# A third one-hot stage, paced weight loads and bursts of three rounds in a pairwise-interaction kernel

### What is the reference?

```python
B, F, E = (512, 32, 64)                      # 32 tables of 1000 to 125000 rows
e = jnp.stack([tbl_0[ids[:, 0]], ..., tbl_31[ids[:, 31]]], axis=1)
row_idx, col_idx = np.triu_indices(32, k=1)  # 496 pairs
p, q = e[:, row_idx, :], e[:, col_idx, :]
z = jnp.einsum('bpe,fpe,bpf->bp', p, kernel, q)     # kernel: 64 x 496 x 64
h = jnp.concatenate([z, dense_ctx], axis=1)         # 512 x 512
h = jnp.maximum(h @ W_top1 + b_top1, 0.0)
h = jnp.maximum(h @ W_top2 + b_top2, 0.0)           # 512 x 256
y = h @ W_top3
```

### Which lines change?

Stage 2 becomes a third hot stage and the ring of one-hot matrices shrinks from four pairs to three. Tables are now issued from ACT's queue and all ids from SP's; three chunks of weights instead of five are issued early, and each later chunk waits until the blocks before the chunk two ahead of it are done. The warm-up has 17 matmuls instead of 24. A burst has three rounds, the sums after a burst take every pending round but the last one of the burst, a sum may follow a turn, and turns that should have landed are placed before and after the sums. The model's constants change with it.

```diff
-RING = 4
-
-HOT_STAGES = (0, 1)
+RING = 3
+
+HOT_STAGES = (0, 1, 2)
...
-EARLY_CHUNKS = 5
-
-
-LOOKUP_US, LANDS_US, FIRST_LOOKUP_US = 5.0, 1.8, 3.3
-FIRST_HOT_US, HOT_STAGE_US = 8.4, 7.1
+EARLY_CHUNKS = 3
+CHUNKS_AHEAD = 2
+
+
+LOOKUP_US, LANDS_US, FIRST_LOOKUP_US = 5.1, 2.2, 3.3
+FIRST_HOT_US, HOT_STAGE_US = 7.0, 6.9
 TURN_US, COPY_US = 0.6, 0.8
 BLOCK_US, SUM_US, SWITCH_US, PRODUCT_US = 0.86, 0.86, 0.1, 1.15
-FIRST_WARM = 24
-BURST = 2
+FIRST_WARM = 17
+BURST = 3
...
     for g, parts in enumerate(all_rounds):
         for n, _ in parts:
             while needs(block[n]) not in turned:
-                while pending and max(pe, product[all_rounds[pending[0]][-1][0]]) + SUM_US <= landed[todo[0]]:
+                while len(pending) > 1 and max(pe, product[all_rounds[pending[0]][-1][0]]) + SUM_US <= landed[todo[0]]:
                     add_sum()
                 turn()
+                if needs(block[n]) in turned and pending and product[all_rounds[pending[0]][-1][0]] <= pe:
+                    add_sum()
             steps.append(("block", n))
...
         if g % BURST == BURST - 1 and g + 1 < len(all_rounds):
+            while todo and landed[todo[0]] <= pe:
+                turn()
             pe += SWITCH_US
-            while pending and pending[0] <= g - BURST:
+            while pending:
                 add_sum()
-            while todo and landed[todo[0]] <= pe + 0.2:
+            while todo and landed[todo[0]] <= pe:
                 turn()
             pe += SWITCH_US
         pending.append(g)
...
-            def load_table(h):
-                t = tables[order[2 * HOT_STAGES[h // 2] + h % 2]].rearrange("(p c) e -> p c e", c=HOT_CHUNKS)
-                sp.dma_start(t_raw[0:112, h, :, :], t[0:112]).then_inc(t_in[h], 16)
-                sp.dma_start(t_raw[112:HOT_ROWS, h, :, :], t[112:HOT_ROWS]).then_inc(t_in[h], 16)
-
...
-            load_hot_ids(0)
-            load_hot_ids(1)
-            load_table(0)
-            load_table(1)
-            load_hot_ids(2)
-            load_hot_ids(3)
-            load_table(2)
-            load_table(3)
+            for h in range(2 * len(HOT_STAGES)):
+                load_hot_ids(h)
             for c in range(EARLY_CHUNKS):
                 load_chunk(c)

-            sp.wait_ge(turned, 3)
             for c in range(EARLY_CHUNKS, chunks):
+                sp.wait_ge(u_ready, edges[c - CHUNKS_AHEAD])
                 load_chunk(c)
...
         @block_ctx.scalar
         def _(act):
+            def load_table(h):
+                t = tables[order[2 * HOT_STAGES[h // 2] + h % 2]].rearrange("(p c) e -> p c e", c=HOT_CHUNKS)
+                act.dma_start(t_raw[0:112, h, :, :], t[0:112]).then_inc(t_in[h], 16)
+                act.dma_start(t_raw[112:HOT_ROWS, h, :, :], t[112:HOT_ROWS]).then_inc(t_in[h], 16)
+
+            for h in range(2 * len(HOT_STAGES)):
+                load_table(h)
             act.dma_start(ident[:, :], ident_d).then_inc(const_in, 16)
```

### Where does the old version spend its time?

The page is one execution under the profiler, slowest core; times in us unless marked ns, Lnnn a source line. Parts: engine busy times, 40 slices in busy tenths (PEclk is TensorE's granted clock), DMA queues, the critical chain, the costliest instruction groups (busy, mean ns, idle before and its releaser), DMA issues.

```text
span 247.4 us, 3085 instructions
## 1 busy us (share of the span) xinstructions
PE 231.5 (94%) x1216; PEld 81.8 (33%) x1216; DVE 163.0 (66%) x169; ACT 17.4 (7%) x28; POOL 111.4 (45%) x116
## 2 busy tenths in 40 slices
PE   8998449889889899999999999999999999999995
PEld 3343113332323333333323333333333323334341
DVE  0992607547669777877797778788888888770000
ACT  2001000000000000000001000000000000000132
POOL 4887777777777777777777770000000000000000
PEclk9999956999999999999999999999999999999999
DMA  5991899311111111111111110000000000000000
GB/s 166 308 401 38 321 399 388 82 30 28 27 25 25 25 34 27 29 27 27 27 29 27 27 31 5 0 0 3 0 0 3 0 0 3 0 0 3 0 0 0
DMA packets 7853, 15.85 MB, mean 64 GB/s; under 512 B 2968, under 2 KB 3356, under 8 KB 7712
## 3 DMA queue, kind: packets, MB, share of 16 engines
q1 hardware_dynamic: 3968, 11.88, 13.1%
q0 software_dynamic: 3584, 3.68, 7.7%
q10 hardware_dynamic: 288, 0.10, 0.2%
HBM read 15.65 MB, written 0.00 MB: 63 GB/s over the span
## 4 chain that ended last, share of the span: by engine, by line
PE 80%; POOL 8%; issue 5%; DMA 3%; DVE 2%; ACT 1%; DVEq 0%
PE u_ps L469 42%; PE z_ps L484 23%; POOL gathered L360 8%; PE t_ps L451 3%; PE u_ps L304 3%; PE u_ps L466 3%; DMA gathered<-in_tbl,ids_sb 3%; PE u_ps L496 2%; PE t_ps L304 1%; DVE prod L416 1%; PE u_ps L490 1%; DMA ids_sb<-in_ids 1%; PE u_ps L470 1%; ACT factor L372 1%; PE u_ps L500 1%
## 5 line engine op out<-in xcount | busy, mean ns | idle before, releaser
L416 DVE TENSOR_TENSOR prod<-u_ps,factor 128x1024 f32<-128x1024 f32 x120 | 139.0, 1218 | 41.4 <-PE u_ps L470 41.3
L360 POOL DMA_INDIRECT gathered<-in_tbl,ids_sb x112 | 111.2, 993 | 36.7 <-issue 33.8
L469 PE MATMUL u_ps<-factor,k_sb 64*128 64x512 f32 x240 | 115.2, 615 | 4.4 <-ACT factor L372 2.7
L470 PE MATMUL u_ps<-factor,k_sb 64*128 64x512 f32 x240 | 115.4, 616 | 0.0
L469 PEld LDWEIGHTS u_ps<-factor,k_sb 64*128 64x128 f32 x240 | 41.9, 189 | 69.8 <-issue 66.1
L484 PE MATMUL z_ps<-prod,sel_sb 128*32 128x512 f32 x496 | 59.6, 598 | 0.3 <-DVE prod L416 0.3
L470 PEld LDWEIGHTS u_ps<-factor,k_sb 64*128 64x128 f32 x240 | 41.2, 189 | 0.0
L484 PEld LDWEIGHTS z_ps<-prod,sel_sb 128*32 128x32 f32 x496 | 12.9, 109 | 42.8 <-issue 21.4
L399 DVE TENSOR_SCALAR h_sb<-hot_ids,hot_rows 128x512 f32<-128x512 int32 x32 | 13.0, 484 | 5.5 <-DMA hot_ids<-in_hot_ids 5.5
L372 ACT COPY factor<-t_ps 128x512 f32<-128x512 f32 x13 | 7.6, 586 | 116.9 <-PE t_ps L451 116.9
L451 PE MATMUL t_ps<-ident,gathered 128*128 128x128 f32 x52 | 9.0, 298 | 5.6 <-DMA gathered<-in_tbl,ids_sb 5.6
(11 more groups left out here) (28 smaller groups left out, 33.8 us busy)
## 6 DMA issues: line engine op xcount, KB each, us to landing
k_sb<-in_kern SPq DMA_DIRECT2D x4, 768.0 KB, 10.6
k_sb<-in_kern SPq DMA_DIRECT2D x4, 736.0 KB, 7.5
gathered<-in_tbl,ids_sb POOLq DMA_INDIRECT x112, 2.5
hot_ids<-in_hot_ids SPq DMA_DIRECT2D x4, 256.0 KB, 4.3
w_sb<-in_w SPq DMA_DIRECT2D x1, 1024.0 KB
t_raw<-in_tbl SPq DMA_DIRECT2D x4, 224.0 KB
k_sb<-in_kern SPq DMA_DIRECT2D x1, 704.0 KB, 13.3
k_sb<-in_kern SPq DMA_DIRECT2D x1, 512.0 KB, 14.0
```

What stands on the lines that cost most here:

```text
L360: pool.indirect_dma_start(gathered[:, d % XG, t, h * E:(h + 1) * E], None, tables[f], bass.IndirectOffsetOnAxis(ap=ids_sb[:, t, f:f + 1], ...
L416: dve.tensor_tensor(prod[:, g % TS, s:s + 2, :], u[:, :, :], factor[:, m:m + 1, :].to_broadcast([P, 2, B]), ALU.mult).then_inc(prod_ready, 1)
L469: pe.matmul(u[:, 0, :], k[0:E, :], factor[0:E, J, :], start=True, stop=True)
L470: last = pe.matmul(u[:, 1, :], k[E:P, :], factor[E:P, J, :], start=True, stop=True)
```

### What were the times without the change?

| what | before |
| --- | --- |
| time, median of 3 runs | 247.79 us (245.49 to 248.22) |
| profiled execution: its own time, its span | 249.22 us, 247.4 us |
| PE busy | 231.5 us (94%) |
| DVE busy | 163.0 us (66%) |
| POOL busy, 112 indirect transfers | 111.4 us (45%) |
| chain that ended last, share of PE | 80% |
| chain, shares of POOL, "issue" and DMA | 8%, 5%, 3% |
| starts of the second and third block of one burst | 170.98 us, 171.84 us |
| PE idle in 40 to 90 us | 3.9 us of 50 |

### Did it help?

The kernel now needs 0.8% more time.

The changed kernel takes 249.32 us (median of 19 runs, 248.09 to 251.73); the kernel before, measured beside it, 248.04 us (19 runs). The ratio is 1.008, 95% interval 1.0055 to 1.0105: slower by 0.8%, where 242 us was forecast. The profiled execution of the changed kernel took 251.73 us, with a span of 249.9 us; PE is busy for 239.4 us of it, 96%, against 231.5 us.

A forecast was written before the change was run, and what follows sets the result against it. PE was taken to bound the kernel almost everywhere; -11 - 3.5 - 1 + 6.3 - 3.5 + 8 = -4.7 us gave 243 from 247.8 us, taken as 242 because early bursts stall less; range 235 to 247 us.

The forecast's parts named there:

- -11 - 3.5 - 1 + 6.3: Opening, in us: idle and slow clock -11, hidden copies -3.5, fewer warm-up products -1, third one-hot stage less one turn +6.3.
- The opening: PE's early gaps, mostly 24 to 40 us: gather wait and slow clock -11 us, hidden copies and neighbouring gaps -3.5 us.
- the wait for stage 3's gather: Opening: stage 3 is gathered about 10 us sooner, removing about 7 us of PE idling in 24 to 40 us.
- the slow clock behind it: Opening: PE at half clock, granted 0.50 from 32 to 40 us; about 4 us to be regained.
- the exposed copies of turned stages: Summing while a turned stage is copied hides copies such as one of 0.59 us, and neighbouring gaps: -3.5 us.
- The front: Before the one-hot stages: fewer warm-up products start them earlier, -1 us.
- The bursts: Blocks and sums on PE: some ten bursts fewer, -3.5 us; late blocks in about 18 long bursts, +8 us.
- a stall in each long burst: Sixth block waits for the third product, ready at 4.64 us, starting about 0.45 us late in about 18 bursts: +8 us.
- fewer changes between blocks and sums: Changing over costs 0.35 us per burst; some ten bursts fewer: -3.5 us.

### Why was the prediction wrong?

**The main cause.** The change contains the gain that was forecast, and three parts that eat it: the longer bursts, sums that run past the end of a PSUM bank while ACT still copies it, and the new order of the front's transfers. With the third one-hot stage and the paced weights kept, but bursts of two rounds, groups of sums that end with a bank and the old front with 19 warm-up products, the kernel took 239.48 us, 3.05% or 8.2 us less than before; forecast were 9.2 us for the parts kept (-11 - 3.5 - 1 + 6.3). As changed it took 249.32 us against 248.04. Of the three parts, bursts of two were worth 1.7% (245.25 us); in a kernel with bursts of two, groups of sums that end with a bank were worth 1.2% (246.13 to 243.12 us); and to that kernel, whose later tables were held back, the old front with 19 warm-up products added another 1.3% (243.12 to 239.48 us).

**The opening: right in kind, and about right in size.** The forecast was that the wait for stage 3's gather, the slow clock behind it and the exposed copies of turned stages would go, 14.5 us in all. From the first block to block 24 the changed kernel won 15.7 us (from 10.76 us behind to 4.95 us ahead) in two profiles, of which the one before lies 1.2 us above its median, so the gain is a little overstated; PE's wait for a gather (5.6 us) and those for copies (2.7 us) are both gone. It takes both the third stage and the paced weights: the third stage alone in the old kernel gave 246.38 us, as PE then waited 5.1 us for the next gather, which landed beside weights moving at 405 GB/s; paced weights with two one-hot stages, all else as changed, gave 254.42 us with a wait of 3.8 us for a gather.

**The front: the step that failed in sign.** The forecast had fewer warm-up products start the one-hot work 1 us sooner. It starts 3.0 us later in the profile (11.14 us against 8.15), because it does not hang on the warm-up products alone: it needs the first ids. Before, the warm-up ended at 8.06 us, with the first matrices ready shortly before; the ids went first on the one queue, and DVE could begin to compare them at 6.65 us (start us, us):

```profile
6.65 12.97 DVE L399 TENSOR_SCALAR h_sb<-hot_ids,hot_rows 128x512 f32<-128x512 int32 x32 [5.51 <-DMA hot_ids<-in_hot_ids]
```

Now the tables of the same stage move at the same time from ACT's queue, and DVE begins at 9.92 us (9.04 to 9.92 in five profiles with this order). With every table held back DVE began at 6.25 us; with only the tables of the second and third one-hot stage held back at 8.96 and 8.47 us; so it is mostly the tables of the same stage that delay the ids. Even with the old front, 19 warm-up products left PE waiting 0.8 us for DVE, and the one-hot work began at 8.58 us, not before 8.15. The Trainium skill, "DMA: Bandwidth & Descriptors", section "Issuing engines are not separate DMA queues", says that transfers from several engines run on the same 16 DMA engines and interleave; the traces agree, as the first ids are used 3.3 us later with tables on the other queue. PE then stood idle for 4.3 us after its warm-up, and in the profiled run the granted clock fell (mean 0.79 from 8 to 16 us; its two levels are 1.2 and 2.4 GHz), so three one-hot stages took 22.5 us instead of the 20.8 us that they took at full clock. In 12 of the 19 runs of the changed kernel the mean granted clock was 0.998 or more, so those were spared this second loss. Forecast for the first block: about 6 us later than before; measured 10.8. PE had no slack in which to lose this: every block moved by as much as the first one, 3.59 us earlier with the old front and 24 warm-up products (248.12 us) and 8.11 us later with all tables held back until the first ids had landed.

**The bursts: right in mechanism, too small in size.** The forecast had a stall in each long burst, as the sixth block needs the third product's buffer, about 0.45 us, 8 us in all, less 3.5 us for fewer changes between blocks and sums. The sixth block was forecast to start 4.82 us into the burst and started at 4.81 us, 0.42 us later than in a kernel in which DVE multiplies only half of the batch. The burst as a whole lasts 8.58 us against 8.06 us with halved products, 0.52 us more, and over all blocks the waits for products come to 9.6 us. Three things were missed. The stall is larger where blocks have two separate products: in the burst around 204 us three blocks wait, 1.07 us together. Changes of kind on PE fell from 77 to 63, which at half of 0.35 us each is an estimated 2.5 us and not 3.5. And three sums in a row can run past the end of a bank, where PE waits 0.8 us for ACT's copy, twice; the forecast had no such term. From block 24 to the last the changed kernel lost 8.3 us where 4.5 were forecast. With `BURST` alone set back to two the kernel took 245.25 us, 0.9907 of before instead of 1.008; with the changed plan alone the old kernel took 252.16 us, 2% more.

**The sum.** The forecast terms add up to -4.7 us; the two profiled executions are 2.5 us apart the other way, 7.2 us off. Front +4.8 us, bursts +3.8, opening -0.5 (with the turn that the third stage saves) and the end after the last block -0.8 make about that. In the medians the change lost 1.3 us and not 2.5, since most runs kept the full clock in the front. Either miss alone would have left 242 us at 246 to 247 us, inside the range of 235 to 247; both together went beyond it.

### What carries over to other kernels?

An accounting of a stall per burst is only half done when the buffers are counted: ask also which of the new neighbours (the next bank's first sum, a block with two separate products) now stand back to back. The transfer that the critical engine needs first belongs at the head, with no bulk beside it; here a second queue only let later bytes run beside it. When a change bundles parts, price each by itself: here the third one-hot stage was worth about 5.7 us beside paced weights and 1 us without them.

### What did the runs show of the hardware that was not expected?

- Two queues were slower than one for the first need: the first ids let DVE begin at 6.25 us alone, at 6.65 to 7.34 us ahead of their tables on the same queue (five profiles), and at 9.04 to 9.92 us with the tables on the other queue (five profiles).
- The hole after the warm-up did not cost the same each time: the mean granted clock was 0.993 in 7 of 19 runs of the changed kernel and 0.998 or more in the others, with medians of 250.7 and 248.8 us. How long PE idled is known for the profiled run alone (4.3 us, clock 0.993).
- The time of the warm-up varies: 24 products took 6.87 us in the kernel before, 8.00 us in the same kernel with only the plan changed, and 8.13 us with the old front in the changed kernel, so a fixed count can itself become the wait.
